# A vision layer whose attention scores move from stacked bf16 terms to fp32 products on four row tiles of TensorE

**Trace summary.** The page is one execution under the profiler, slowest core; times in us unless marked ns, Lnnn a source line. Parts: engine busy times, 40 slices in busy tenths (PEclk is TensorE's granted clock), DMA queues, the critical chain, the costliest instruction groups (busy, mean ns, idle before and its releaser), DMA issues.

```text
span 417.1 us, 5910 instructions
## 1 busy us (share of the span) xinstructions
PE 359.8 (86%) x2164; PEld 121.0 (29%) x2164; DVE 260.2 (62%) x557; ACT 212.4 (51%) x390; POOL 44.4 (11%) x38
## 2 busy tenths in 40 slices
PE   3776799999999996999999998999989999828960
PEld 2221133333333342223333332233323332313210
DVE  0035989999883784469983885569876831421222
ACT  1110156666664764455655665656567675524521
POOL 9020200200120200001130200001210000110001
PEclk9989579999999999699999998999989999965897
DMA  8545050510620307000400316002100300100041
GB/s 296 240 114 114 4 213 1 122 34 2 199 94 0 77 6 176 3 2 1 102 4 0 75 50 130 4 0 62 44 2 1 88 20 2 25 0 2 2 102 25
DMA packets 9615, 25.43 MB, mean 61 GB/s; under 512 B 2460, under 2 KB 2716, under 8 KB 9588
## 3 DMA queue, kind: packets, MB, share of 16 engines
q1 hardware_dynamic: 9360, 23.93, 21.4%
q10 hardware_dynamic: 228, 1.14, 0.8%
HBM read 20.70 MB, written 4.36 MB: 60 GB/s over the span
## 4 chain that ended last, share of the span: by engine, by line
PE 61%; DVE 17%; DMA 10%; ACT 4%; SPq 4%; issue 3%; POOL 1%; POOLq 0%; ACTq 0%; DVEq 0%
PE bank L540 12%; PE bank L525 11%; PE bank L516 10%; DVE mx L874 7%; PE bank L475 6%; PE bank L610 6%; DMA kst<-qk_dram 5%; PE bank L630 3%; PE bank L616 3%; SPq L298 3%; PE bank L607 2%; PE bank L612 1%; DMA wgb<-gate_dram 1%; DMA pk<-pack 1%; PE bank L484 1%
## 5 line engine op out<-in xcount | busy, mean ns | idle before, releaser
L874 DVE TENSOR_REDUCE mx<-bank 128x1 f32<-128x512 f32 x256 | 164.7, 684 | 43.4 <-PE bank L516 42.9
L733 ACT ACTIVATE pt<-bank 128x512 f32<-128x512 f32 x256 | 137.8, 595 | 79.1 <-PE bank L525 78.5
L516 PE MATMUL bank<-kst,qst 96*128 96x512 bf16 x256 | 92.9, 400 | 14.1 <-DMA kst<-qk_dram 9.1
L540 PE MATMUL bank<-pt,vv 128*32 128x256 f32 x1024 | 80.5, 398 | 1.3 <-DVE osb L897 1.2
L525 PE MATMUL bank<-qst,kst 99*128 99x512 bf16 x256 | 80.4, 394 | 0.7 <-ACT pt L733 0.4
L516 PEld LDWEIGHTS bank<-kst,qst 96*128 96x128 bf16 x256 | 24.5, 99 | 76.6 <-DVE mx L874 37.4
L540 PEld LDWEIGHTS bank<-pt,vv 128*32 128x32 f32 x1024 | 22.2, 109 | 51.2 <-issue 22.9
L610 PE MATMUL bank<-h1t,pk 128*128 128x512 f32 x64 | 35.4, 675 | 0.7 <-issue 0.7
L388 POOL TENSOR_TENSOR st<-st,halfpow 128x8 f32<-128x8 f32 x8 | 13.1, 1641 | 214.0 <-DVE st L926 214.0
L475 PE MATMUL bank<-xs,wtok 128*64 128x512 f32 x128 | 33.2, 664 | 0.9 <-DVE wtok L841 0.9
L525 PEld LDWEIGHTS bank<-qst,kst 99*128 99x128 bf16 x256 | 20.1, 99 | 44.0 <-ACT pt L733 16.8
(11 more groups left out here) (100 smaller groups left out, 259.8 us busy)
## 6 DMA issues: line engine op xcount, KB each, us to landing
xs<-x SPq DMA_DIRECT2D x16, 544.0 KB, 7.7
wgb<-gate_dram SPq DMA_DIRECT2D x16, 256.0 KB, 4.7
qk_dram<-parts SPq DMA_DIRECT2D x24, 128.0 KB, 2.4
qst<-qk_dram SPq DMA_DIRECT2D x8, 192.0 KB, 3.2
kst<-qk_dram SPq DMA_DIRECT2D x8, 192.0 KB, 3.6
qst<-qk_dram SPq DMA_DIRECT2D x8, 128.0 KB, 3.1
kst<-qk_dram SPq DMA_DIRECT2D x8, 128.0 KB, 3.5
out<-y SPq DMA_DIRECT2D x8, 128.0 KB, 2.4
```

The costliest lines, as they stand in the source:

```text
L516: pe.matmul(bank[:, :], qst[0:KS, h, 128 * m:128 * m + 128], kst[0:KS, h, c * HALF:(c + 1) * HALF], start=True, stop=True).then_inc(sm_ful ...
L540: mm = pe.matmul(ot_bank[32 * j:32 * j + 32, 0:256], vv[:, m, h, :], pt[:, m % NPT, 256 * j:256 * j + 256], start=(m == 0), stop=(m == NT ...
L733: act.activation(pt[:, s % NPT, c * HALF:(c + 1) * HALF], r_bank[t.bank("r", key, 3)][:, :], ACT.Exp, scale=SCALE).then_inc(r_free, 1)
L874: dve.tensor_reduce(mx2[:, h, m, c:c + 1], sm_bank[t.bank("sm", key, 3)][:, :], AX.X, ALU.max).then_inc(sm_free, 1)
```

**Old kernel.**

| | before |
|---|---|
| time, median of 3 (lowest to highest) | 422.54 us (417.69 to 424.11) |
| the profiled execution: its own time, and its span | 419.36 us, 417.1 us |
| TensorE matmuls (PE), busy in the span | 359.8 us, 86% |
| weight loads (PEld) | 121.0 us, 29% |
| VectorE (DVE) | 260.2 us, 62% |
| ScalarE (ACT) | 212.4 us, 51% |
| GpSimd (POOL) | 44.4 us, 11% |
| mean granted TensorE clock | 0.933 of full speed |

**Computes.**

```python
h = _L0_tok_ref(x, W)                 # 16-step patches, real FFT, linear: (4, 1024, 64)
# attention: 4 heads of 16 dimensions, 1024 tokens
q, k, v = heads(x @ Wq.T + bq), heads(x @ Wk.T + bk), heads(x @ Wv.T + bv)
attn = softmax(einsum('bhnd,bhmd->bhnm', q, k) * SCALE)
out = einsum('bhnm,bhmd->bhnd', attn, v)      # heads joined, rounded to bf16
h = _layernorm(h + out @ Wo.T + bo)
# feed-forward: a shared three-layer net and 4 experts of three layers, top 2 by softmax gates
h = _layernorm(h + shared + gated)
```

**Change tried.** Queries and keys stay in fp32 (`qf`, `kf`), each head in a lane of 32 partitions: 16 rows and, for the scores, a row of ones against a row of negated maxima. A step issues the scores of the two heads of a pair for one half of the queries, and between them two maximum tiles of the other pair (the next batch's first pair in the second half of a turn), so that the four matmuls lie on four row tiles. The splitting, the stacks and their passage through DRAM are gone; the row of maxima goes straight into `qf` by DMA. Tokens lie in two halves on partitions 0 to 63 and 64 to 127, and the query and key projections, the second shared layer and the first expert layer run as two row tiles of 64 rows; the first shared layer is one matmul with a block-diagonal weight. The output and the second residual come out with tokens on the partitions, by products with `ident` that add the residual in place of some transposes. The first turn holds 80 maximum tiles (three a step), the loop turns 64, the last 32.

```diff
-TERMS_Q = (0, 1, 2, 0, 1, 0)
-TERMS_K = (2, 1, 0, 1, 0, 0)
-RUNS = ((0, 3), (3, 5), (5, 6))
-KS = 16 * len(TERMS_Q)
-KM = KS + 3
-GATE_ROW = 96
+LANE = 32
+KS, KM = DH, DH + 1
...
+STEPS = 32
+LAG = 2
...
+T3_AT, AOT_AT, WO_AT, SQUARES1_AT, VAR1_AT, NORM1_AT, H1T_AT, LOGITS_AT = 3, 4, 5, 5, 6, 8, 9, 10
+TOKEN_STEPS = (6, 6, 6, 6, 7, 7, 7, 7)
+CLIP_AT, QK_AT, V_AT = 8, 9, 11
+LESS_AT, SHARE_AT, RANK_AT, CHOOSE_AT, GATES_AT = 11, 13, 14, 15, 16
+WEIGH_AT = {21: 0, 22: 1}
+L3_AT, R2T_AT, SQUARES2_AT, VAR2_AT, NORM2_AT = 24, 25, 25, 26, 28
...
+FFN_AT = {10: [("s1",)], 11: [("s2",)], 12: [("e1", 0)], 13: [("e1", 1)], 14: [("e2", 0, 0)], 15: [("e1", 2)],
+          16: [("e2", 1, 0)], 17: [("e1", 3)], 18: [("e2", 0, 1)], 19: [("e2", 1, 1)]}
...
+def _tiles(who, pair, c):
+
+    return [(who, "x", 2 * pair + hh, i, k) for i in range(4 * c, 4 * c + 4) for k in range(2) for hh in range(2)]
...
+_A1, _N0 = [("a", 1, 0), ("a", 1, 1)], [("n", 0, 0), ("n", 0, 1)]
+BESIDE = {"loop": _beside({1: ("a", "t", 0, 1)}, _A1 + _N0, (2,) * 32),
+          "first": _beside({}, [("a", 0, 1)] + _A1 + _N0, (3,) * 26 + (2,) + (0,) * 5),
+          "last": _beside({1: ("a", "t", 0, 1)}, _A1, (2,) * 16 + (0,) * 16),
+          "epilogue": {_s: [] for _s in range(STEPS)}}
+
+BESIDE["first"] = {_s: [e for e in q if e != ("n", "t", 0, 1)] for _s, q in BESIDE["first"].items()}
+PROLOGUE_MAX = _tiles("n", 0, 0)
...
-                sp.wait_ge(parts_out, 96 * (b + 1))
...
+            def max_row(t, who, pair, c):
+                b = t.batch(who)
+                sp.wait_ge(sm_free, t.uses("sm", (who, "t", pair, c)) + 4)
+                for hh in range(2):
+                    row = LANE * (2 * pair + hh) + DH
+                    sp.dma_start(qf[row:row + 1, b % 2, c * HALF:(c + 1) * HALF].rearrange("p (j n) -> p j n", j=4),
+                                 mrow[4 * hh:4 * hh + 4, c, :]).then_inc(mrow_in[c], 16)
...
             def project_qk(t):
-                pe.wait_ge(hc_done, 2 * t.n + 2)
-                for c in range(2):
-                    bank = sm_slot(t, ("n", "qk", c))
-                    pe.matmul(bank[:, :], w("wqk"), hc[:, c * HALF:(c + 1) * HALF],
-                              start=True, stop=True).then_inc(sm_full, 1)
+                pe.wait_ge(hc_done, t.n + 1)
+                for name, slot, full, ring in (("q", r_slot, r_full, "r"), ("k", sm_slot, sm_full, "sm")):
+                    for s in range(2):
+                        bank = slot(t, ("n", name, s))
+                        pe.matmul(bank[:, :], w("w" + name, 64 * s, 64 * s + 64), hc[64 * s:64 * s + 64, :],
+                                  start=True, stop=True, tile_position=(64 * s, 0)).then_inc(full, 1)
...
             def project_v(t):
-                bank = sm_slot(t, ("n", "vt"))
-                for c in range(2):
-                    mm = pe.matmul(bank[64 * c:64 * c + 64, :], w("wv"), hc[:, c * HALF:(c + 1) * HALF],
+                bank = sm_slot(t, ("n", "v"))
+                for i in range(4):
+                    mm = pe.matmul(bank[:, 128 * i:128 * i + 128], hc[:, 128 * i:128 * i + 128], w("wv"),
                                    start=True, stop=True)
                 mm.then_inc(sm_full, 1)
...
-            def turn_values(t):
...
-            def maxima(t, keys):
...
-                    if key[1] == "t":
...
-                    pe.matmul(bank[:, :], qst[0:KS, h, 128 * m:128 * m + 128], kst[0:KS, h, c * HALF:(c + 1) * HALF],
-                              start=True, stop=True).then_inc(sm_full, 1)
...
-            def scores(t, s):
-                h, m = s // NT, s % NT
-                if m == 0:
-                    pe.wait_ge(mrow_in, 16 * (H * t.a + h + 1))
-                for c in range(2):
-                    bank = r_slot(t, ("a", "st", s, c))
-                    pe.matmul(bank[:, :], kst[0:KM, h, 128 * m:128 * m + 128], qst[0:KM, h, c * HALF:(c + 1) * HALF],
-                              start=True, stop=True).then_inc(r_full, 1)
-
...
+                if what == "t":
+                    pair, c = key[2:]
+                    pe.wait_ge(max_done, 4 * b + 2 * pair + c + 1)
+                    pe.transpose(bank[0:8, 0:128], ngm[:, pair, c, :], ident).then_inc(sm_full, 1)
+                    return
+                h, i, k = key[2:]
+                if who == "n" and (h, i, k) == (0, 0, 0):
+                    pe.wait_ge(r_free, t.uses("r", ("n", "q", 1)) + 4)
+                    pe.wait_ge(sm_free, t.uses("sm", ("n", "k", 1)) + 4)
+                pe.matmul(bank[:, :], qf[LANE * h:LANE * h + KS, b % 2, 128 * i:128 * i + 128],
+                          kf[LANE * h:LANE * h + KS, b % 2, k * HALF:(k + 1) * HALF],
+                          start=True, stop=True, tile_position=(LANE * h, 0)).then_inc(sm_full, 1)
+
+            def scores(t, s, hh):
+                pair, c, m = s // 16, s // 8 % 2, s % 8
+                h = 2 * pair + hh
+                if m == 0 and hh == 0:
+                    pe.wait_ge(mrow_in[c], 32 * (2 * t.a + pair + 1))
+                bank = r_slot(t, ("a", "st", s, hh))
+                pe.matmul(bank[:, :], kf[LANE * h:LANE * h + KM, t.a % 2, 128 * m:128 * m + 128],
+                          qf[LANE * h:LANE * h + KM, t.a % 2, c * HALF:(c + 1) * HALF],
+                          start=True, stop=True, tile_position=(LANE * h, 0)).then_inc(r_full, 1)
+
+            def quad(t, s):
+
+                beside = t.beside[s]
+                for n in range(2):
+                    if t.a is not None:
+                        scores(t, s, n)
+                    for key in beside[n:n + 1]:
+                        maximum(t, key)
+                for key in beside[2:]:
+                    maximum(t, key)
...
+                for hh in range(2):
+                    for i in range(2):
+                        j = 2 * hh + i
+                        mm = pe.matmul(ot_bank[32 * j:32 * j + 32, 0:256], vv[:, b % 2, m, 2 * pair + hh, :],
+                                       pt[:, s % NPT, hh, 256 * i:256 * i + 256], start=(m == 0), stop=(m == 7),
+                                       tile_position=(0, 32 * j))
                 mm.then_inc(pv_done, 1)
...
-                if name == "r1t":
-                    pe.wait_ge(r1_done, t.p + 1)
...
+                for i in range(4):
+                    pe.matmul(m_bank[:, 128 * i:128 * i + 128], aot[:, 128 * i:128 * i + 128], w("wo"),
+                              start=True, stop=False)
+                    mm = pe.matmul(m_bank[:, 128 * i:128 * i + 128], raw[:, t.p % 2, 128 * i:128 * i + 128], ident,
+                                   start=False, stop=True)
                 mm.then_inc(m_full, 1)
...
-            def turn_logits(t):
-                for i in range(NT):
-                    mm = pe.transpose(m_bank[:, E * i:E * i + E], logits[:, 128 * i:128 * i + 128], ident[0:E, 0:E])
+            def logits(t):
+                m_slot(t, ("p", "gl"))
+                for i in range(4):
+                    mm = pe.matmul(m_bank[:, 2 * E * i:2 * E * i + 2 * E], h1t[:, 128 * i:128 * i + 128], w("gw"),
+                                   start=True, stop=True)
                 mm.then_inc(m_full, 1)
...
-            def ffn_step(t, kind, ch):
...
+            def ffn_step(t, step):
+                kind = step[0]
                 if kind == "s1":
-                    pe.wait_ge(h1t_done, 2 * t.p + ch + 1)
+                    pe.wait_ge(h1t_done, t.p + 1)
+                    pe.matmul(r_slot(t, ("p", "s1"))[:, :], w("s1"), h1t[:, :], start=True, stop=True).then_inc(r_full, 1)
                 if kind == "s2":
-                    pe.wait_ge(r_free, t.uses("r", ("p", "e3", ch)) + 4)
-                bank = r_slot(t, ("p", kind, ch))
-                if kind == "s1":
-
-                    mm = pe.matmul(bank[0:64 + E, :], w("s1"), h1t[:, s], start=True, stop=True)
-                elif kind[0] == "e":
-                    e = int(kind[1])
-                    mm = pe.matmul(bank[:, :], w("e1")[:, 128 * e:128 * e + 128], h1t[:, s], start=True, stop=True)
-                elif kind == "s2":
...
+                                  start=True, stop=True, tile_position=(64 * s, 0)).then_inc(r_full, 1)
+                if kind == "e1":
+                    e = step[1]
+                    for s in range(2):
+                        pe.matmul(r_slot(t, ("p", "e1", e, s))[:, :], w("e1", 64 * s, 64 * s + 64)[:, 128 * e:128 * e + 128],
+                                  h1t[64 * s:64 * s + 64, :], start=True, stop=True,
+                                  tile_position=(64 * s, 0)).then_inc(r_full, 1)
...
+                    for s in range(2):
+                        lhs = (w("s3"), w("e3")[:, 0:64], w("e3")[:, 64:128])[k]
+                        rhs = (s2o[:, s, :], e2g[:, s, 0, :], e2g[:, s, 1, :])[k]
+                        mm = pe.matmul(bank[64 * s:64 * s + 64, :], lhs, rhs, start=(k == 0), stop=(k == 2))
+                mm.then_inc(sm_full, 1)
+
```

(280 more changed lines are left out.)

609 lines of the change are left out of this document (189 added, 420 removed).

**Forecast.** The prediction took TensorE to bound the kernel; +49 us for the fp32 groups, savings of 18, 9, 9 and 10, and 9 for added products summed to +12 on 422.5 us: 434 us, range 400 to 475.

**Effect.** Run time went up by 39.2%.

The changed kernel takes 589.46 us (median of 4, 582.86 to 593.34) beside 421.24 us before: the ratio is 1.392, with a 95% interval of 1.370 to 1.414 (runs of a disturbed clock are left out of it). The profiled execution spans 583.9 us. The forecast was 434 us, at most 475.

What follows compares the result with a forecast made beforehand.

Steps and rivals of the forecast that it cites:

- the sum of TensorE's own work: Whole kernel: the added matmul time less the savings, plus the added products, came to +12 us on 422.5 us.
- the price of the score and maximum matmuls: Score and maximum matmuls made fp32: 162 groups, 173 us against 128 x 0.97 = 124 us, so +49 us.
- One group at 1.07 us: Score and maximum matmuls: one group of row tiles, whether two or four, takes about 1.07 us.
- the claim that tiles overlap: Matmuls on separate tiles run side by side, inferred from token matmuls at 1.04 us a pair against 1.11 us alone.
- the savings: Taken off: first expert layer -18 us, shared layers about -9, waits of the maxima -9, start and tail about -10.
- The fifth matmul: First turn: 26 steps hold a fifth matmul that repeats a tile, each counted as a further group of about 1.07 us.
- The start itself: Start of the kernel: its round trip through DRAM, together with the tail, was to save about 10 us.
- its second half has pairs: Last turn: its second half runs pairs instead of full groups of four, counted within the 162 groups.
- the first expert layer: First expert layer: half of its 35.4 us was to come off, -18 us.
- the two shared layers: Shared layers: two of the four matmuls of each batch in each of two layers come off, about -9 us.
- the products that carry bias and residual: Products with identity and the bias product: they were to add about 9 us.
- The forecast's tail: Score and maximum matmuls: row tiles that overlap only in twos would take the time past 475 us; no separate chance given.

**Why the prediction was wrong.**

The main cause of the loss is TensorE's clock. The forecast took every duration from rows at the full clock, 2.4 GHz, and its sum has no term for a change of clock; that is the step that failed. In the changed kernel the mean granted clock fell from 0.933 to 0.739. With the two levels of 1 and 0.5 that is about 305 us at 1.2 GHz, (1 - 0.739) x 2 x 583.9, beside 56 us before. A group of four score and maximum matmuls took 2.02 us there instead of 1.07, nearly twice as long, so by an estimate from these figures each of those microseconds costs at most half of itself: 152 against 28 us, at most 124 of the 167 us by which the span grew. The proof is a change of one constant: when the four row tiles read all 32 rows of their lanes instead of 17 and 16, the added rows zero, the same columns streamed and the same waits in place, the clock returned to 0.930, the span fell by 106 us (583.9 to 478.3), and the kernel took 485.0 us instead of 589.5. A whole group took 1.07 us at the full clock with 17 and 16 rows and with 32, so the added rows changed the clock and not the work.

What TensorE did before the clock fell or rose fits this. The clock fell at 40.5 us, in the start's pause before the first scores, after 1.3 us in which TensorE did a single matmul of 0.27 us. Through the whole first turn, in which TensorE was busy 169.0 of 171 us but almost only with row tiles and weighings, it stayed at 0.5 nearly throughout. The one rise in that turn came at 112.2 us, behind the eight 128x128 value products (109.88 to 111.89), and was lost again at 115.6 us. The lasting rise came at 224.8 us, behind the full 128x128 products of the output:

```profile
221.71 0.80 PE L447 MATMUL bank<-pk,aot 128*128 128x128 f32 x2
...
224.43 0.57 PE L447 MATMUL bank<-pk,aot 128*128 128x128 f32 x2
224.84 0.39 PE L449 MATMUL bank<-pk,raw 128*128 128x128 f32 x2
225.15 0.69 PE L398 MATMUL bank<-qf,kf 17*128 17x512 f32 x1
```

Near 300 us it fell again, once little but groups and weighings was left in the steps. When all 32 rows were read, the clock fell in the same pause of the start and stayed at 0.5 through the first steps, in which scores and maxima used the same two tiles (64 rows; TensorE busy 31.5 of 31.5 us from 43.0 to 74.5 us). It rose at 77 us, as soon as groups on four tiles had begun (74.5 us), and stayed to the end of the last turn. So a TensorE that is busy by its records is not thereby granted the full clock. The Trainium skill, in TensorE: Matmul & The Clock Gate (The HAM clock gate), says that the default state is throttled, that activity releases the throttle, and makes it a matter of how busy the engine has been. The 169.0 busy us at 0.51 differ from that, if busy is taken as the profile takes it; between these two kernels the occupied rows decided. They are not all that counts: with the 32 rows kept and the scores in bf16, TensorE was busy 37.1 of 37.5 us in one stretch of the first turn, at a clock of 0.5. Which quantity the chip counts, no run here shows.

The rivals. Waiting banks as the reason, tried by a maximum that reads 64 of 512 columns: in a single run the span fell by 27 us only and the clock rose to 0.763, so this adds to the loss and does not make it. By the estimate above up to 20 of the 27 us are themselves clock (264 us at 1.2 GHz in place of 305). Pauses as the reason: 1.8 us before the fall near 300 us, TensorE had waited 0.86 us for VectorE. When all 32 rows were read, the same step had the same wait, and the clock stayed at 1.00 through the whole turn. The first line is from the changed kernel, the second from the one with 32 rows:

```profile
298.06 0.64 PE L425 MATMUL bank<-pt,vv 128*32 128x256 f32 x8 [0.86 <-DVE osb L747]
...
232.33 0.64 PE L425 MATMUL bank<-pt,vv 128*32 128x256 f32 x8 [0.86 <-DVE osb L747]
```

The fp32 type by itself is not the reason either, as the same fp32 products ran at 0.930.

The second step that failed is the sum of TensorE's own work, forecast at +12 us. With the clock given back by the 32 rows, the span is still 61 us above the kernel before, 478.3 against 417.1. The term that was mis-sized most is the price of the score and maximum matmuls, 162 groups at 1.07 us each, +49 us. With 32 rows they kept TensorE busy for 230.0 us beside 150.7 before, +79 us: 45 us of it up to the end of the first turn, 10 in each loop turn and 15 in the last turn. One loop turn before, and the same with 32 rows (windows of these matmuls alone):

```profile
111.30:203.30 92.00, 37.09 (x129) 10.20 (x128) 0.00 (x0) 0.96 0.23 63
...
150.30:246.60 96.30, 46.85 (x263) 14.59 (x257) 1.41 (x2) 1.00 0.06 15
```

The terms of the sum:

- One group at 1.07 us was right where its four matmuls come together, and so was the claim that tiles overlap. The Trainium skill, in TensorEngine Tiling (Array Packing), Theoretical Speedup, gives up to 4 times for contractions of at most 32; the trace agrees, 1.07 us for four beside 1.05 us for a score matmul that ran alone. It does not help here, because the four it replaces took 0.97 us in bf16: one fp32 product takes 1.05 us where a bf16 one took about 0.24, and that gives back what the tiles win.
- The loop turns cost 96.3 us with 32 rows against 92.0 and 89.7: 11 us for both. Forecast were 64 groups at 0.10 us more, 6 us, less the savings. But of the 32 groups of a loop turn only 13 took 1.07 us, at the full clock throughout. Three are split by the turning of the maxima, which stands between the two scores, and take 1.05 and 1.06 us; the other 16 take 1.20 to 2.50 us, and their matmuls start in ones and twos. The longest ran as two pairs, with a wait between them for a bank of the feed-forward that ScalarE was still reading, and ended at 194.16 us:

```profile
191.65 0.69 PE L398 MATMUL bank<-qf,kf 32*128 32x512 f32 x1
...
193.10 0.69 PE L398 MATMUL bank<-qf,kf 32*128 32x512 f32 x1 [0.32 <-ACT e1o L618]
```

- The start and first turn cost 39 us more, the largest part. The fifth matmul was forecast at 1.07 us and took 0.84, less than forecast: a step of the first turn ran 2.48 us (102.50 to 104.98, with 32 rows), a step with a whole group and nothing else 1.64. That is about 22 us over 26 steps. The forecast did not have the half clock of this stretch, whose mean is 0.85 even with 32 rows: the first groups use the same two tiles for scores and maxima, and the clock came back only at 77 us, 34 us after it fell. The start itself did become shorter, by 10 us, as forecast: the first score matmul starts at 42.5 us beside 52.3.
- The last turn cost 12 us more, as its second half has pairs. Some did not even pair: with 32 rows two scores took 1.90 us, nearly twice the 1.05 us of one, right behind matmuls of the feed-forward, which uses the same three banks:

```profile
389.40 1.96 PE L398 MATMUL bank<-qf,kf 32*128 32x512 f32 x4
391.30 0.64 PE L425 MATMUL bank<-pt,vv 128*32 128x256 f32 x8
```

- The savings were too large: the first expert layer fell by 14 us (35.4 to 21.1), not 18, the two shared layers by 6, not 9 (9.4 and 8.4 us before, 5.4 and 6.1 us with 32 rows), and the products that carry bias and residual came to 24 us (6.6, 6.2, 5.4 and 5.6) for 14 before (4.3, 5.3 and 4.3), so 10, about the 9 that were forecast.

That fp32 makes this remainder was tried by keeping the 32 rows and storing queries, keys and maxima in bf16, which leaves out the precision of fp32 in the scores: in a single run the kernel took 409.5 us, 75 less and 11 below the kernel before, with a group at 0.32 us. So with bf16 the same row tiles and the same order of work are not slower than the kernel before. In bf16 the products also fill their banks sooner; how the remainder divides between streaming, half clock and banks that come free singly is read from the traces, not tried part by part.

The forecast's tail, above 475 us because row tiles overlap only in twos, named a mechanism that does occur, in part of the groups of the loop and last turns, but that is not what carried the time past 475 us: whole groups overlapped in fours, and most of the loss came from the clock.

**What to carry to other kernels.**

Before packing small matmuls on row tiles, count the rows that stay empty: here, with 66 of 128 rows occupied, the clock sat at half speed for most of a turn in which the engine was busy 169.0 of 171 us, and reading zero rows to fill the lanes cost nothing (1.07 us a group either way) and gave back 104 us. Look at the granted clock again afterwards: full lanes did not hold it when the same products were made in bf16 (0.827). Compare the price of a step and not of an instruction: four fp32 matmuls side by side (1.07 us) were no faster than four bf16 ones in turn (0.97 us). And count how many groups will be whole: only 13 of the 32 in a loop turn were. In a profile, read the granted clock beside the busy share, and distrust a busy share that rises together with the records of instructions that were left alone.

**What the runs showed of the hardware.**

- Zero rows count: filling the lanes with zeros moved the mean granted clock from 0.739 to 0.930, with the same products.
- Row tiles in bf16, with all lanes read, run four matmuls of 512 columns in 0.32 us at the full clock, against 1.07 us in fp32.
- Full lanes do not always hold the clock: with all 32 rows read but bf16 in place of fp32, the groups took a third of the time, and the mean clock went from 0.930 to 0.827. In one stretch of 37.5 us it was 0.5 with TensorE busy for 37.1. The cause of this is not shown.
